# First FFN: ScalarE normalizes all 16 tiles, the router runs ahead of the shared groups, and one-hot tables read PSUM

**Trace summary.** The page is one execution under the profiler, slowest core; times in us unless marked ns, Lnnn a source line. Parts: engine busy times, 40 slices in busy tenths (PEclk is TensorE's granted clock), DMA queues, the critical chain, the costliest instruction groups (busy, mean ns, idle before and its releaser), DMA issues.

```text
span 672.6 us, 11100 instructions
## 1 busy us (share of the span) xinstructions
PE 552.5 (82%) x3678; PEld 368.9 (55%) x3716; DVE 487.7 (73%) x1009; ACT 230.5 (34%) x457; POOL 329.7 (49%) x296
## 2 busy tenths in 40 slices
PE   1485877849999999809879999989959999999970
PEld 1243333428777777504648566544347777777520
DVE  3888799976777777659887663749847777777588
ACT  1335765243333333103515343453323333333130
POOL 0363354765777776403140303054667677775360
PEclk9988998969999999957999999999979999999985
DMA  8875700044444521083200100110026454520099
GB/s 324 314 290 186 296 1 1 0 156 132 163 157 147 188 95 33 2 308 98 95 32 32 50 14 17 63 48 1 0 68 199 139 165 158 168 96 17 10 382 357
DMA packets 35554, 84.15 MB, mean 125 GB/s; under 512 B 8618, under 2 KB 8746, under 8 KB 34352
## 3 DMA queue, kind: packets, MB, share of 16 engines
q0 software_dynamic: 15040, 33.60, 15.3%
q1 hardware_dynamic: 13408, 37.13, 15.0%
q10 hardware_dynamic: 7056, 12.74, 5.0%
HBM read 61.92 MB, written 37.22 MB: 147 GB/s over the span
## 4 chain that ended last, share of the span: by engine, by line
PE 56%; DVE 27%; issue 6%; ACT 4%; DMA 3%; POOL 3%; ACTq 0%; another core or an unknown queue 0%; DVEq 0%; SPq 0%; POOLq 0%
PE bank L641 13%; PE bank L871 6%; PE bank L872 6%; PE bank L875 6%; PE bank L852 6%; DVE x L963 4%; DVE x L961 4%; DVE w L980 3%; DVE st L989 3%; PE bank L771 2%; PE bank L813 2%; PE bank L890 2%; PE bank L805 2%; PE bank L650 2%; PE bank L868 2%
## 5 line engine op out<-in xcount | busy, mean ns | idle before, releaser
L382 POOL DMA_INDIRECT y_d<-xT,sidx x94 | 95.3, 1014 | 58.5 <-DVE xT L1232 52.9
L376 POOL DMA_INDIRECT work<-xn_d,gidx x94 | 99.4, 1058 | 39.0 <-issue 25.7
L871 PE MATMUL bank<-w,xT 128*128 x376 | 89.1, 277 | 0.0
L872 PE MATMUL bank<-w,xT 128*128 x376 | 89.0, 276 | 0.0
L351 POOL TENSOR_TENSOR rstd<-veps,mhalf 128x4 f32<-128x4 f32 x12 | 13.5, 1121 | 144.8 <-DVE veps L998 144.8
L569 ACT ACTIVATE xT<-bank 128x128 f32<-128x128 f32 x94 | 26.1, 278 | 169.9 <-PE bank L875 169.9
L1211 DVE TENSOR_TENSOR xT<-xT,bank 128x128 f32<-128x128 f32 x94 | 27.0, 287 | 76.5 <-ACT xT L569 76.5
L641 PE MATMUL bank<-xT,sw 128*128 128x512 f16 x336 | 78.7, 393 | 4.4 <-ACT shared L494 2.2
L641 PE MATMUL bank<-w,work 128*128 x282 | 76.2, 379 | 1.6
L1223 DVE TENSOR_TENSOR xT<-bank,xT 128x512 f16<-128x512 f32 x94 | 63.8, 679 | 5.5 <-ACT xT L575 5.5
L852 PE MATMUL bank<-keep,work 128*128 128x128 f32 x376 | 58.5, 279 | 10.7 <-DMA work<-xn_d,gidx 10.7
(11 more groups left out here) (181 smaller groups left out, 1102.8 us busy)
## 6 DMA issues: line engine op xcount, KB each, us to landing
xT<-y_d SPq DMA_DIRECT2D x16, 512.0 KB, 7.4
w<-w_in SPq DMA_DIRECT2D x7, 1024.0 KB, 6.4
xn_d<-xn ACTq DMA_DIRECT2D x20, 256.0 KB, 2.0
work<-y_d SPq DMA_DIRECT2D x10, 512.0 KB, 7.5
x<-x_in SPq DMA_DIRECT2D x4, 1024.0 KB, 12.9
out<-x ACTq DMA_DIRECT2D x16, 256.0 KB, 5.6
w<-w_in SPq DMA_DIRECT2D x1, 3584.0 KB, 11.6
xn_d<-work ACTq DMA_DIRECT2D x12, 256.0 KB, 2.2
```

What stands on the lines that cost most here:

```text
L376: pool.indirect_dma_start(xg[:, s, :], None, xn_d[l][:, :], bass.IndirectOffsetOnAxis(ap=gidx[:, b:b + 1], axis=0), bounds_check=last_toke ...
L382: pool.indirect_dma_start(y_d[l][:, :], bass.IndirectOffsetOnAxis(ap=sidx[:, b:b + 1], axis=0), yo[:, s, :], None, bounds_check=last_resul ...
L871: pe.matmul(o, xgT[:, r, c, 0, :], weights(c, 0), start=False, stop=False)
L872: pe.matmul(o, xgT[:, r, c, 0, :], weights(c, 1), start=False, stop=False)
```

**Starting point.**

| | before |
|---|---|
| median of 3 runs | 675.32 us (674.13 to 675.4) |
| profiled execution | 674.91 us, its span 672.6 us |
| TensorE matmul busy in the span | 552.5 us (82%) |
| VectorE busy | 487.7 us (73%) |
| ScalarE busy | 230.5 us (34%) |
| GpSimd busy | 329.7 us (49%) |
| mean granted TensorE clock | 0.939 of full speed |

**Reference program.**

```python
x = x + 0.5 * ffn(layernorm(x))
x = x + attn(layernorm(x))
x = x + 0.5 * ffn(layernorm(x))

def ffn(xt):   # 16 experts in 4 groups of 4
    scores = softmax(xt @ router_w + router_b) + router_bias
    # keep the 2 groups with the largest maximum, then the best 2 experts (idx) within them
    gate[token, idx] = scores[token, idx]
    y = sum over experts: gate[:, e] * ((silu(xt @ w1 + b1) * (xt @ w2 + b2)) @ w3 + b3)
    z = (silu(xt @ sw1 + sb1) * (xt @ sw2 + sb2)) @ sw3 + sb3      # shared expert, all tokens
    return y + z
```

**Patch.** In the first FFN, ScalarE normalizes a tile as `rstd * x + shift`, with `shift = -mean * rstd` worked out for four tiles at once on VectorE. The 16 tiles go through transposition and router one after the other, before shared group 0; the exponential of the router stands inside group 0's gate-up loop, and the prefix between groups 1 and 2. Group 0's transposed tiles lie in the place of `w3`, which is loaded once group 0's gate and up are done. The four transfers of `x` are issued ahead of the other inputs except the router's weights. `PIECES` and `CUTS` are set anew: no piece is taken ahead of the choice, 18 between its steps, 11 in the slots, 19 behind the index. In both FFNs, the comparisons that make the one-hot tables read the count and the table entries from PSUM, where two copies put them. The diff, cut to its core:

```diff
+        shift = veps[:, 0:G, :]
...
-        PIECES = [[0, 0, 4, 0, 2, 2, 2, 2], [2, 2, 2, 2, 2, 2, 2, 2], [2, 2, 2, 2, 1, 1, 0, 0], [0, 0, 0, 0, 3, 3, 2, 2]]
-        CUTS = [0, 12, 28, 36, NP]
+        PIECES = [[2, 1, 1, 1, 1, 1, 2, 1], [2, 1, 1, 1, 1, 1, 2, 1], [2, 2, 2, 1, 1, 1, 1, 1], [0, 0, 0, 0, 5, 4, 4, 4]]
+        CUTS = [0, 0, 18, 29, NP]
...
+        first_xT = w3[:, 0:2048].bitcast(F16).rearrange("p (c v n) -> p c v n", c=KC, v=2)
         last_xT = work[:, 2048:4096].bitcast(F16).rearrange("p (c v n) -> p c v n", c=KC, v=2)
...
             sp.dma_start(x[:, 0:GT, :], xv[:, 0:GT, :]).then_inc(x_s[0], 16)
             sp.dma_start(raw_rw, rw_in).then_inc(rw_s, 16)
+            for g in range(1, G):
+                sp.dma_start(x[:, g * GT:(g + 1) * GT, :], xv[:, g * GT:(g + 1) * GT, :]).then_inc(x_s[g], 16)
+            sp.dma_start(work[:, 0:NONCE], once_in).then_inc(once_s, 16)
             sp.dma_start(raw_sw12, sw12_in).then_inc(sw12_s, 16)
-            sp.dma_start(work[:, 0:NONCE], once_in).then_inc(once_s, 16)
-            sp.dma_start(x[:, GT:2 * GT, :], xv[:, GT:2 * GT, :]).then_inc(x_s[1], 16)
             sp.dma_start(raw_sw3, sw3_in).then_inc(sw3_s, 16)
             sp.dma_start(bo[:, :], bo_in).then_inc(bo_in_s, 16)
-            for g in range(2, G):
-                sp.dma_start(x[:, g * GT:(g + 1) * GT, :], xv[:, g * GT:(g + 1) * GT, :]).then_inc(x_s[g], 16)
 
             n12 = KC * E * 2 * FI
             for n, tiles in enumerate(BEHIND):
@@ -330,6 +332,7 @@
                 sp.dma_start(w12[:, 2 * PIECE + first:2 * PIECE + end], w12_in[:, first:end]).then_inc(w12_s[n], 16)
             sp.wait_ge(trc_s, NT)
             sp.wait_ge(wlo_s, SMALL)
+            sp.wait_ge(gu_s, 2 * SF)
             sp.dma_start(w3[:, 0:2 * PIECE], w12_in[:, n12 - 2 * PIECE:]).then_inc(w3_s, 16)
             sp.dma_start(w3[:, 2 * PIECE:], w3_in[:, 0:E * D - 2 * PIECE]).then_inc(w3_s, 16)
             for slot in range(2):
...
             pool.wait_ge(mhalf_s, 1)
-            rsqrt(0)
-            rsqrt(1)
+            for g in range(G):
+                rsqrt(g)
...
 
-            def shared_part(l, g, beside_gate_up=(), beside_down=(), beside=None, between=None):
+            def normalize(g, i):
+
+                j = LN_AT["f0", g, i]
+                if i == 0:
+                    act.wait_ge(shift_s, g + 1)
+                if slot_before(j):
+                    act.wait_ge(tr_s, TR_AT[LN_TILE[slot_before(j)[-1]]] + 1)
+                    act.wait_ge(xn_out[XN_AT[j]], 16 * stores_from(XN_AT[j], range(j)))
+                nc.scalar.activation(xn_slots[XN_AT[j]], x[:, g * GT + i, :], ACT.Identity, bias=shift[:, g, i:i + 1],
+                                     scale=rstd[:, g, i:i + 1]).then_inc(xn_s, 1)
+
+            def shared_part(l, g, beside=None, between=None):
...
-                    for tile in beside[m] if beside else share(beside_gate_up, m):
+                    for tile in beside[m] if beside else ():
                         copy_T(*tile)
+                    if u == m == 0:
+                        router_exp(l)
                     if m == 2:
                         high_part(0)
...
             nc.scalar.activation(nmax[:, :], mhalf[:, :], ACT.Silu).then_inc(warm_s, 1)
             act.wait_ge(keep_in_s, 16)
-            for i in range(2):
-                copy_T("f0", 0, i)
-            high_parts(0, 1)
-            for i in range(2, GT):
-                copy_T("f0", 0, i)
-            high_parts(1, SMALL - 1)
+            for i in range(GT):
+                normalize(0, i)
+            for g in range(G):
+                for i in range(GT):
+                    copy_T("f0", g, i)
+                    if g < G - 1:
+                        normalize(g + 1, i)
+                    if (g, i) == (0, 1):
+                        high_parts(0, 1)
+                    if g == 2:
+                        high_parts(1 + i, 1)
+                    if g == 3 and i % 2:
+                        high_parts(1 + KC + i // 2, 1)
             act.wait_ge(sb2_s, 1)
-            shared_part(0, 0, [("f0", g, i) for g in (1, 2) for i in range(GT)], [("f0", 3, i) for i in range(GT)])
-            router_exp(0)
+            shared_part(0, 0)
             for g in range(1, G):
                 shared_part(0, g)
...
             pe.wait_ge(keep_in_s, 16)
-            for i in range(GT):
-                fill("f0", 0, i)
+            for g in range(G):
+                for i in range(GT):
+                    fill("f0", g, i)
             flush()
-            shared_part(0, 0, [("f0", g, i) for g in (1, 2) for i in range(GT)], [("f0", 3, i) for i in range(GT)])
+            shared_part(0, 0)
             shared_part(0, 1)
-            shared_part(0, 2, between=prefix)
+            prefix(0)
+            shared_part(0, 2)
             shared_part(0, 3, between=table)
             experts(0)
             for i in range(GT):
...
                 shb = [P, NT, NBP]
+                count, entry = bank[1][:, 256:256 + P], bank[1][:, 384:384 + NK]
+                ve.tensor_copy(count, cnt16[:, :])
+                settle(ve.tensor_copy(entry, kc(C_TK, NK)))
                 for k in range(TOPK):
                     half = slice(k * NT, (k + 1) * NT)
-                    ve.tensor_tensor(ohr[:, half, :], cnt16[:, :].unsqueeze(1).to_broadcast([P, NT, P]),
+                    ve.tensor_tensor(ohr[:, half, :], count.unsqueeze(1).to_broadcast([P, NT, P]),
                                      r_h[:, half].unsqueeze(2).to_broadcast([P, NT, P]), ALU.is_equal)
-                    settle(ve.tensor_tensor(obv[:, half, :], cnt16[:, 0:NBP].unsqueeze(1).to_broadcast(shb),
+                    settle(ve.tensor_tensor(obv[:, half, :], count[:, 0:NBP].unsqueeze(1).to_broadcast(shb),
                                             b_h[:, half].unsqueeze(2).to_broadcast(shb), ALU.is_equal))
-                    ve.tensor_tensor(obv[:, half, :], obv[:, half, :], kc(C_TK + k * NT, NT).unsqueeze(2).to_broadcast(shb), ALU.mult).then_inc(onehot_s, 1)
+                    ve.tensor_tensor(obv[:, half, :], obv[:, half, :], entry[:, half].unsqueeze(2).to_broadcast(shb), ALU.mult).then_inc(onehot_s, 1)
 
             def route_index(l):
 
@@ -1244,16 +1263,22 @@
                     if b >= 2:
                         block_out(l, b - 2)
 
+            def shifts(g):
+
+                ve.wait_ge(rstd_s, g + 1)
+                ve.scalar_tensor_tensor(out=shift[:, g, :], in0=mv[:, g, :, 0], scalar=-1.0, in1=rstd[:, g, :], op0=ALU.mult,
+                                        op1=ALU.mult).then_inc(shift_s, 1)
+
             stats("f0", 0)
-            for i in range(GT):
-                normalize("f0", 0, i)
+            shifts(0)
+            stats("f0", 1)
             once = lambda c, n: work[:, c:c + n]
 
             def bias_parts(dst, col, n, mask, scratch):
 
                 raw = once(col, n)
                 hi, mid = (work[:, c:c + n // 2].bitcast(BF16) for c in scratch)
-                acc = work[:, 1280:1280 + n]
+                acc = work[:, 5120:5120 + n]
                 m = [keep[:, mask + k:mask + k + 1] for k in range(3)]
                 settle(ve.tensor_copy(hi, raw))
                 settle(ve.tensor_tensor(raw, raw, hi, ALU.subtract))
@@ -1265,46 +1290,43 @@
                 return ve.tensor_copy(dst, acc)
 
             low_part("f0", 0, 0)
+            shifts(1)
             low_part("f0", 0, 1)
             low_parts(0, 1)
             low_part("f0", 0, 2)
             low_part("f0", 0, 3)
-
-            ve.tensor_scalar(kc(C_SB2, SF), kc(C_SB2, SF), WS, None, ALU.mult).then_inc(sb2_s, 1)
-            low_parts(1, KC)
-            stats("f0", 1)
-            for i in range(GT):
-                normalize("f0", 1, i)
             stats("f0", 2)
             low_part("f0", 1, 0)
+            shifts(2)
+            ve.tensor_scalar(kc(C_SB2, SF), kc(C_SB2, SF), WS, None, ALU.mult).then_inc(sb2_s, 1)
             low_part("f0", 1, 1)
-            for i in range(GT):
-                normalize("f0", 2, i)
             low_part("f0", 1, 2)
+            stats("f0", 3)
             low_part("f0", 1, 3)
-            stats("f0", 3)
-            low_parts(1 + KC, SF)
+            shifts(3)
+            ve.wait_ge(once_s, 16)
+            ve.tensor_copy(cnt16[:, :], once(S_R, P))
             low_part("f0", 2, 0)
-            low_part("f0", 2, 1)
-            low_parts(SMALL, PIECES[0][2])
-            low_part("f0", 2, 2)
-            low_part("f0", 2, 3)
-            for i in range(GT):
-                normalize("f0", 3, i)
-            ve.wait_ge(once_s, 16)
-            ve.wait_ge(consts_s, 1)
-            ve.tensor_copy(cnt16[:, :], once(S_R, P))
             settle(ve.tensor_scalar(kc(C_TK, TOPK * NT), kc(C_TK, TOPK * NT), float(P), kc(C_P, 1), ALU.mult, ALU.add))
             for n in range(TOPK):
                 ve.tensor_scalar(kc(C_TK + n * NT, NT), kc(C_TK + n * NT, NT), float(n - T - P), None, ALU.add)
```

(37 more changed lines are left out.)

**Forecast.** VectorE was taken to set the pace, with TensorE later once relieved; table about 14 us earlier, partly given back by 19 late pieces, experts' last piece 139 to 140 us against 147.5: about 8 us, perhaps 10, so 666 us (655 to 674).

**After the run.** The edit cost 0.66% of the run time.

The kernel became slower: 679.66 us (678.95 to 679.76, 4 runs) against 675.31 us (674.13 to 675.4), a ratio of 1.0066 with a 95% interval of 1.0046 to 1.0087. The profiled execution's span is 677.8 us against 672.6, so 5.2 us more.

What follows compares the result with a forecast made beforehand.

Steps and rivals of the forecast that it cites:

- VectorE sets the pace, so less work for it is less time: First FFN, routing to experts: VectorE limits; taking 13.4 us of normalizations off it helps shorten the kernel by about 8 us.
- The table comes about 14 us earlier: Table matmul, 130.6 us before: follows TensorE's three groups, prefix and fourth gate and up, ending near 116 us.
- the first phase: All 16 tiles through the router before routing: ends near 48 us, not 72, at about 2 us VectorE work per tile.
- the one-hots at 109 us: First FFN's one-hot tables: ready near 109 us, from 48 us, with 29 pieces between routing's steps where 24 were.
- The 19 pieces behind the index: Weight splits before the experts: from about 121 us at some 0.96 us each, ending near 139 to 140 us, against 147.5.
- The one-hots got shorter: One-hot operations reading PSUM: 2.3 us for a comparison that took 3.3, about 4 us less in all.
- the rest of the program shifted unchanged: After the experts start: shifts unchanged; the second FFN's one-hots finish ahead of a TensorE that is busy anyway.
- The price of the longer tail: Behind the table: 19 pieces left behind the index where 12 were, giving back some of the table's 14 us.
- The slower way that I named: First phase loses 8 us to store-delayed slots, late pieces take 1.4 us each: ends near 683 us; slower overall 0.13.

**Why the prediction was wrong.**

The prediction was 666 us, about 9 us less; the kernel took 679.66, 4.4 us more.

**The main cause.** The table matmul, which turns the routing's one-hot tables into indices, comes no earlier than before (130.55 us against 130.57), and behind it VectorE has 19 weight pieces left to split where it had 12, so that the experts start 23.2 us after the table and not 18.2; the rest of the program takes the same 524 us. With 5 of the 19 pieces moved forward, and ScalarE's share of them, the kernel took 675.13 us, as long as before, and the table came no later (129.58 us). With the old order (tiles between the steps of group 0) and the old division, but ScalarE's normalizations and the PSUM tables kept, it took 670.44 us. With the kernel before left as it was and only 7 pieces moved behind, to make 19, it took 677.46 us.

**"VectorE sets the pace, so less work for it is less time" failed.** It was true of the kernel before, in which TensorE waits 2.9 us for the last one-hots. But it held by only a few microseconds: with only the one-hot tables read from PSUM (672.33 us) the table already follows TensorE's fourth gate and up at once, and VectorE waits 3.7 us for it. The 13.4 us of normalization taken off VectorE then buy little: with the old order kept, moving them to ScalarE as well, with the transfers of the input first, brought the table from 125.84 to 125.66 us and the median from 672.33 to 670.44, and VectorE waited 12.4 us longer for ScalarE and for the table.

**"The table comes about 14 us earlier" is the step that failed.** It came 0.02 us earlier. I added TensorE's side as a start at 48 us, three shared groups of 18 us, the prefix (the running counts, which need VectorE's choice of experts) and 10.4 us more, which came to 116. In the trace group 0 starts at 52.7 us, the three groups take 20.1, 18.4 and 20.1 us, and TensorE waits 6.7 us for the choice in front of the prefix: 130.55. So of the 14.6 us that were missing, 4.7 are the late start, 4.5 the longer groups and 6.7 a wait that the sum did not have at all, less 1.3 for a shorter prefix. The wait is the end of a chain that I did not look for. The choice on VectorE takes a weight piece between its steps, the piece's high part stands in ScalarE's queue behind a step of group 0 or 1, and VectorE waits for it; TensorE then waits for the choice; and the high parts for the next pieces stand behind group 2, which now stands behind the prefix, so VectorE waits once more, 5.6 us at a stretch, before it can go on to the one-hots. With the prefix put back behind group 2's gate and up, and that group's pieces a step or two later, the table came at 126.86 us and the kernel took 676.72. The late start of group 0 belongs to the new order: before, its first matmuls ran from about 22 us on, between the tiles. No run took this start or the longer groups away by themselves.

**The share of VectorE was counted as work, and was waiting.** I let the first phase end at 48 us by VectorE's work per tile; the routing began at 53.0, with VectorE busy for 33.2 us of these 53 and waiting 9.8 us for ScalarE's copies of the tiles. I put the one-hots at 109 us, 61 us behind the start of the routing; they were ready at 128.7. From 53 to 131 us VectorE was busy for 56.5 us of 78. It waited 4.8 us for the router's exponential, which stands in ScalarE's queue behind group 0's first step, and to 155 us 14.2 us for high parts of pieces. The splitting itself also took longer, 45.7 us to 150 us against 39.0 before, which takes back half of the 13.4 us; why was not tested.

**What was right.** The 19 pieces behind the index took 16.7 us (135.8 to 152.5), 0.88 us each where I had 0.96. The one-hots got shorter by 5.1 us (13.4 to 8.3) where I expected 4, and the rest of the program shifted unchanged. The price of the longer tail stood in the sum; what was to pay for it did not come.

**The slower way that I named**, normalizations that wait for slow stores and late pieces at 1.4 us each, had the right sign and the wrong reason. The stores of the normalized rows do suffer: a median of 6.4 and 7.3 us each, against 2.0 and 2.1 with the weights' transfers held back. But holding those back brought the table only 1.5 us forward and the median down by 1.3, and the late pieces took 0.88 us each, not 1.4.

**What to carry to other kernels.**

Before taking work off the engine that sets the pace, ask how far behind it the next one is: here VectorE led by a few microseconds, and a smaller edit, the one-hot tables alone, used all of it. Work that is handed out between the steps of another engine's queue is only as early as that queue; after a new order, look at where the freed engine waits, and divide the work again, since here five more pieces taken in its waiting time made the table no later, and each piece left behind the last dependency cost about 0.6 us.

**What the runs showed of the hardware.**

The big one-hot comparison, with both inputs in SBUF, took 3.24 to 3.36 us in all four of its runs in the kernel before, and GpSimd was at work during a part of each; with the count read from PSUM it took 2.28 us, although GpSimd was adding from 117.8 to 123.2 us during the first of them. The multiplication of the second table with both inputs in SBUF took 0.96 us once, when it began at 122.5 us with GpSimd idle (from 121.7 to 122.9), and 1.90 us the next time, at 128.6 us, when GpSimd was at work from 128.1 to 129.7; with one input in PSUM it took 0.94 and 0.95 us. The Trainium skill, page "SBUF — State Buffer", section "Who interferes with whom", says that a VectorE instruction with two SBUF inputs contends with a GpSimd instruction that reads SBUF, and that one with at most one SBUF input, outside the two-port modes, does not. These times agree with it, but no run here measured the comparison in SBUF with GpSimd idle throughout, and the count in PSUM is a float32 copy of a float16 one, so for the comparisons place and type changed together.

TensorE's granted clock fell to half, 1.2 of 2.4 GHz, while it waited 6.7 us for the choice, and stayed there through the prefix and for some 4 us of dense matmuls behind it. Windows of TensorE in the changed kernel (from:to, us, busy, instructions, granted clock, DMA share, GB/s):

```profile
90.00:98.00 8.00, 1.31 (x11) 0.73 0.00 0
98.00:100.00 2.00, 2.00 (x29) 0.50 0.00 0
100.00:102.00 2.00, 2.00 (x12) 0.50 0.00 0
102.00:104.00 2.00, 2.00 (x7) 0.53 0.00 0
104.00:106.00 2.00, 2.00 (x11) 1.00 0.00 0
```

Group 2's gate and up took 12.2 us there, against 10.4 us at full clock: a wait of 6.7 us cost another 1.8. Group 0's took 12.0 us with a granted clock of 1.00 in the records; why was not found.
